# Another order of the outer products, transfers issued by ScalarE, GpSimd sums in the first layer norm, and fewer drains before evacuations

### What is the reference?

```python
def ffn(x, w1, b1, w2, b2):                  # w1: 1024 x 4096, w2: 4096 x 1024
    h = gelu(x @ w1 + b1)
    return h @ w2 + b2

x = x + 0.5 * ffn(layernorm(x))              # x: 4 x 4096 x 1024, float32
x = x + attn(layernorm(x))                   # RMS norm, in_w (x and gate), conv of 3 taps, pw_w,
                                             # forward and backward scan of 64 states, gate, out_w
x = x + 0.5 * ffn(layernorm(x))
```

### Which lines change?

- The outer products run in the order P1, P2, P5, P6, P7, P3, P4 in place of P1, P6, P5, P2, P7, P3, P4. In scheme H, P1 and P2 both go to result block (0,0); ScalarE copies P1's result to block (0,1) before P2 is added (80 new copies), and the activation of block (0,0) moves from i = 4 to i = 2. The activation of a unit's last block (1,0) is done as one block at the start of the next unit.
- T1 is made by GpSimd at i = 0 of its own unit, T2 by VectorE at i = 2; the weight sums S2 to S4 and their stores move by one to two outer products.
- The transfers of the background layer norms, of the residuals and of the results are issued by ScalarE in place of SyncE.
- The first layer norm (n1a) takes its mean from sums made by GpSimd and one matmul in place of eight; the squares of two column groups overlap in two buffers.
- The pieces of the background norms are spread over the steps by a table. The first load of the weights moves ahead of that of `pw_w`.
- No drain stands in front of the evacuations of the inner products P1, P6 and P4 (the first, fourth and sixth in `INNER`).

Transfers whose functions move unchanged from SyncE to ScalarE are left out of the diff.

```diff
-OUTER = ("P1", "P6", "P5", "P2", "P7", "P3", "P4")
+OUTER = ("P1", "P2", "P5", "P6", "P7", "P3", "P4")
...
-        HDEST = {0: (0, 0), 1: (0, 1), 2: (1, 1), 3: (0, 0), 4: (1, 0), 5: (0, 1), 6: (1, 0)}
-        HFROM = {1: (0, 0), 4: (0, 1)}
+        E_AT = {"P1": 0, "P6": 1, "P5": 2, "P2": 3, "P7": 4, "P3": 5, "P4": 6}
+
+        def e_blk(name):
+            return E0 + E_AT[name] * EB
+
+
+        HDEST = {"P1": (0, 0), "P2": (0, 0), "P5": (1, 1), "P6": (0, 1), "P7": (1, 0), "P3": (0, 1), "P4": (1, 0)}
+        HFROM = ("P7",)
...
+            return U.c == 0 if U.scheme == "E" else OUTER[i] in ("P1", "P5")
...
+        PARTS = {"n1b": {1: (0,), 2: (1,), 3: (2,), 5: (3,), 6: (4,)},
+                 "n2a": {1: (0,), 2: (1,), 3: (2,), 4: (3,), 5: (4,), 6: (5,), 8: (6,), 9: (7,), 10: (8,), 11: (9,), 12: (10,)},
+                 "n2b": {0: (0, 1), 1: (2, 3), 2: (4, 5), 3: (6, 7), 4: (8, 9), 5: (10,)},
+                 "n3b": {0: (0,), 1: (1,), 2: (2,), 3: (3,), 4: (4,)}}
+        PARTS["n3a"] = PARTS["n1b"]
+        ROOTS = {"n1b": 2, "n3a": 2, "n2a": 5, "n2b": 1, "n3b": 0}
+
+        def norm_parts(u, i, j):
+
+            s = step_no(u, i, j)
+            return [(name, q, k) for (name, q), x in NM_AT.items() for k in PARTS[name].get(s - step_no(*x), ())]
+
+        def norm_roots(u, i, j):
+            s = step_no(u, i, j)
+            return [nq for nq, x in NM_AT.items() if s - step_no(*x) == ROOTS[nq[0]]]
+
+
+        BY_PE = ("n1b", "n2b")
...
                 elif i == 0:
                     store_s(u, 1, U.q[2])
-                    store_s(u, 2, U.q[3])
+                elif i == 1:
                     store_s(u, 3, U.q[1])
-                    load_w(u, 3)
                 elif i == 2:
+                    store_s(u, 2, U.q[0])
                     e.wait_ge(STS[0], at("STS0", u))
                     load_w(u, 6)
-                elif i >= 3 and u + 1 < NU:
+                else:
                     if U.gen and i == 4:
                         store_s(u, 4, U.q[3])
-                    if i < 6 or not UNITS[u + 1].gen:
+                    if u + 1 < NU:
                         head_loads(u + 1, i - 3)
...
-                    for name, q, k in back_jobs(7 * u + i):
-                        if k == 0:
-                            back_load(name, q)
-                        elif k == 8:
-                            back_store(name, q)
                     if u == 0 and i == 5:
...
-                o, a, b, op = {1: (2, 1, 2, ALU.add), 2: (3, 2, 0, ALU.subtract),
-                               3: (1, 0, 1, ALU.subtract), 4: (3, 0, 3, ALU.subtract)}[k]
+                o, a, b, op = {1: (2, 1, 2, ALU.add), 2: (0, 2, 0, ALU.subtract),
+                               3: (1, 0, 1, ALU.subtract), 4: (3, 3, 0, ALU.subtract)}[k]
                 if k == 1:
                     e.wait_ge(SLOT[q[1]], at("SLOT%d" % q[1], u, "A21"))
                     e.wait_ge(SLOT[q[2]], at("SLOT%d" % q[2], u, "A22"))
                 elif k == 2:
-                    e.wait_ge(SLOT[q[0]], at("SLOT%d" % q[0], u, 0))
-                    if u > 0:
-                        e.wait_ge(STEP, at("STEP", u - 1, 6, 6))
+                    e.wait_ge(STEP, at("STEP", u, 0, 6))
                 elif k == 4:
                     e.wait_ge(STEP, at("STEP", u, 1, 6))
-                    e.wait_ge(STS[1], at("STS1", u))
-                    e.wait_ge(SLOT[q[0]], at("SLOT%d" % q[0], u, 3))
...
-                    e.wait_ge(STEP, at("STEP", u, 1, 6))
+                    e.wait_ge(STEP, at("STEP", u, 3, 6))
                 elif which == "T3":
+                    e.wait_ge(VBG, at("VBG", "T2", u))
...
+            for q in range(4):
+                ln_sum("n1a", q, "xs")
+                e.drain()
...
-                if U.cold:
-                    t_big(u, "T1")
                 for i in range(7):
                     nu, ni = (u, i + 1) if i < 6 else (u + 1, 0)
                     more = nu < NU
                     made = more and UNITS[nu].gen
-                    if U.gen and i == 0:
+                    if i == 0:
+                        t_big(u, "T1")
+                    if U.gen and i == 1:
+                        S_sum(u, 3)
+                    if U.gen and i == 2:
                         S_sum(u, 2)
...
+                    if i == 3:
+                        t_big(u, "T3")
+                    if i == 5 if U.gen else i == 4:
+                        t_big(u, "T4")
...
-                    if U.gen and i == 0:
-                        S_sum(u, 3)
-                    if U.gen and i == 2:
+                    if U.gen and i == 3:
                         S_sum(u, 4)
+                    if i == 6 and made:
+                        S_sum(nu, 1)
...
+                if name == "n1a":
+                    T = tmp_of(name, q)
+                    e.wait_ge(ABG, at("ABG", "sq", name, q))
+                    for h in range(8):
+                        e.matmul(s2, ONES[:, :], pool[:, T + h * n:T + h * n + n], start=h == 0, stop=h == 7)
+                    e.wait_ge(BSUM, at("BSUM", "xs", name, q))
+                    e.matmul(m, ONES[:, :], sum_row(name, q, "xs"), start=True, stop=True
+                             ).then_inc(MISC, up("MISC", "stat", name, q))
+                elif name in BY_PE:
...
+            def transfers(u, i):
+
+                U = UNITS[u]
+                for name, q, k in back_jobs(7 * u + i):
+                    if k == 0:
+                        back_load(name, q)
+                    elif k == 8:
+                        back_store(name, q)
+                if u in FIN_U and i == 1:
+                    fin_load(u, 0)
+                if u in FIN_U and i == 3:
+                    fin_load(u, 1)
+                if u - 1 in FIN_U:
+                    if i == 0:
+                        fin_load(u - 1, 2)
+                        fin_store(u - 1, 0)
+                    elif i == 1:
+                        fin_load(u - 1, 3)
+                        fin_store(u - 1, 1)
+                    elif i == 2:
+                        fin_store(u - 1, 2)
+                        fin_store(u - 1, 3)
+                if U.kind == "out":
+                    if i == 1:
+                        out_load(u, 0)
+                    elif i == 4:
+                        out_load(u, 1)
+                        out_store(u, 0)
...
+            squares("n1a", 0)
+            squares("n1a", 1)
             for q in range(4):
-                squares("n1a", q)
                 mean2("n1a", q)
+                if q < 2:
+                    squares("n1a", q + 2)
                 roots("n1a", q)
...
+                    transfers(u, i)
+                    if u == 1 and i == 0:
                         e.wait_ge(SG, at("SG", 0))
-                    if U.scheme == "H" and i == 4:
-                        e.wait_ge(EVAC, at("EVAC", u, 3, 6))
+                    if U.scheme == "H" and i == 2:
+                        e.wait_ge(EVAC, at("EVAC", u, 1, 6))
                         result_block(U, 0, 0)
+                    if i == 0 and L is not None and L.scheme == "H" and not U.cold:
+                        e.wait_ge(EVAC, at("EVAC", u - 1, 6, 6))
+                        result_block(L, 1, 0)
                     if U.scheme == "H" and i == 6:
                         e.wait_ge(EVAC, at("EVAC", u, 5, 6))
                         result_block(U, 0, 1)
...
                             r, c = GOES[INNER[j]][0]
                             act(c_sub(U, i, r, c), ps_ap(step_no(u, i, j), U.n), AF.Identity
                                 ).then_inc(ACOPY, up("ACOPY", u, i, j))
-                        if i == 0 and j < 4 and L is not None and L.scheme == "H" and not U.cold:
-                            if j == 0:
-                                e.wait_ge(EVAC, at("EVAC", u - 1, 6, 6))
+
+                        if U.scheme == "H" and i == 0 and j in (5, 6):
+                            e.wait_ge(EVAC, at("EVAC", u, 0, 4 if j == 5 else 6))
+                            for r, c in ((0, 0), (0, 1)) if j == 5 else ((1, 1), (1, 0)):
                                 e.drain()
-                            op = result(L, 1, 0, j)
-                            if j == 3:
-                                op.then_inc(AFIN, up("AFIN", u - 1, 1, 0))
-                        if u in NEAR and (i, j) in ST_AT[NEAR[u]]:
-                            mean2(NEAR[u], ST_AT[NEAR[u]][(i, j)])
-                        if u in NEAR and (i, j) in SQ_AT[NEAR[u]]:
-                            squares(NEAR[u], SQ_AT[NEAR[u]][(i, j)])
-                        if u in NEAR:
-                            for q, (ni, nj) in enumerate(NM_AT[NEAR[u]]):
-                                if 7 * (i - ni) + j - nj == (2 if NEAR[u] == "n2b" else 0):
-                                    roots(NEAR[u], q)
-                        for name, q, k in back_jobs(7 * u + i):
-                            if k == 2 and j == 6:
-                                squares(name, q)
```

(137 more changed lines are left out.)

339 lines of the change are left out of this document (107 added, 232 removed).

### What does the profiler show before the change?

How to read it: one execution, slowest core, us unless ns; L and a number is a source line. 1 busy time by engine, 2 the same in 40 slices (tenths; PEclk the granted TensorE clock), 3 DMA queues, 4 the chain that set the end, 5 groups by cost and what they waited for, 6 DMA issues and landing times.

```text
span 3928.2 us, 49706 instructions; the slowest of 8 cores (3873.4 to 3928.2 us)
## 1 busy us (share of the span) xinstructions
PE 3531.3 (90%) x15136; PEld 2914.2 (74%) x15136; DVE 2767.2 (70%) x3538; ACT 536.9 (14%) x838; POOL 1372.6 (35%) x861
## 2 busy tenths in 40 slices
PE   5999999898898987988679988799999999999997
PEld 4867777677687775776565776688888878888886
DVE  4746768778865856767773787776777686576677
ACT  1211101000121101010120111121020111110011
POOL 2546665776222322312450364222222111221211
PEclk8999889999999998999899999899999999999999
DMA  4636355346666465565454356555555666555555
GB/s 143 197 116 186 110 185 176 139 168 209 201 195 172 151 179 136 162 173 189 136 179 156 119 193 196 188 182 193 188 175 175 216 200 205 177 172 173 174 174 174
DMA packets 258381, 680.56 MB, mean 173 GB/s; under 512 B 22224, under 2 KB 60112, under 8 KB 223056
## 3 DMA queue, kind: packets, MB, share of 16 engines
q1 hardware_dynamic: 258128, 677.38, 53.9%
HBM read 509.21 MB, written 168.08 MB: 172 GB/s over the span
## 4 chain that ended last, share of the span: by engine, by line
PE 67%; DVEq 11%; DVE 9%; DMA 6%; issue 3%; POOL 2%; POOLq 1%; ACT 0%; SPq 0%; ACTq 0%
PE ps L974 60%; DVEq L1293 8%; DVE pool L1186 6%; DMA pool<-w_subsums 4%; PE ps L930 2%; DVEq L1193 2%; DVE pool L1194 2%; PE pm L905 1%; PE pm L867 1%; POOLq L693 1%; POOL pool L740 1%; PE pm L870 1%; DVE pool L1202 1%; PE ps L945 1%; POOL pool L698 1%
## 5 line engine op out<-in xcount | busy, mean ns | idle before, releaser
L974 PE MATMUL ps<-pool 128*128 128x256 f32 (+1 forms) x14112 | 3247.4, 392 | 319.8 <-DVE pool L1186 171.0
L974 PEld LDWEIGHTS ps<-pool 128*128 128x128 f32 x14112 | 2726.0, 195 | 836.9 <-issue 403.5
L1186 DVE TENSOR_TENSOR pool<-ps,pool 128x512 f32<-128x512 f32 (+1 forms) x1776 | 1217.9, 698 | 915.7 <-PE ps L974 835.6
L740 POOL TENSOR_TENSOR pool<-pool 128x512 f32<-128x512 f32 (+1 forms) x432 | 614.9, 1455 | 1549.1 <-PE ps L974 1102.4
L1186 DVE TENSOR_TENSOR pool<-pool 128x512 f32<-128x512 f32 (+1 forms) x1152 | 1075.0, 942 | 46.1 <-POOL pool L740 20.7
L698 POOL TENSOR_TENSOR pool<-pool 128x512 f32<-128x512 f32 x280 | 389.4, 1394 | 442.4 <-PE ps L974 358.2
L1020 ACT ACTIVATE pool<-pool,smalls_s 128x512 f32<-128x512 f32 (+1 forms) x384 | 249.2, 717 | 1013.9 <-DVE pool L1194 728.3
L1020 ACT ACTIVATE pool<-ps 128x512 f32<-128x512 f32 (+2 forms) x275 | 165.2, 601 | 1512.5 <-PE ps L974 1481.4
L1194 DVE TENSOR_TENSOR pool<-pool 128x512 f32<-128x512 f32 (+4 forms) x340 | 299.9, 882 | 58.2 <-DMA pool<-x_fm 13.0
L720 POOL TENSOR_TENSOR pool<-pool 128x2048 f32<-128x2048 f32 x40 | 186.6, 4665 | 128.8 <-DMA pool<-w_raw 124.1
L1020 ACT ACT_TABLE_LOAD x33 | 42.3, 1283 | 344.5 <-DVE pool L1186 199.1
(11 more groups left out here) (50 smaller groups left out, 488.0 us busy)
## 6 DMA issues: line engine op xcount, KB each, us to landing
pool<-w_subsums SPq DMA_DIRECT2D x728, 256.0 KB, 3.0
pool<-w_raw SPq DMA_DIRECT2D x128, 1024.0 KB, 5.9
pool<-w_sums SPq DMA_DIRECT2D x104, 1024.0 KB, 5.4
w_subsums<-pool SPq DMA_DIRECT2D x280, 256.0 KB, 2.2
w_sums<-pool SPq DMA_DIRECT2D x40, 1024.0 KB, 7.3
pool<-x SPq DMA_DIRECT2D x12, 1024.0 KB, 7.8
pool<-x_fm SPq DMA_DIRECT2D x8, 1092.0 KB, 12.1
pool<-x_fm SPq DMA_DIRECT2D x8, 1024.0 KB, 9.1
```

The lines of the kernel that those rows point to most:

```text
L740: op = e.tensor_tensor(out=t_blk(dst, n, rr, cc), in0=b_sub(U, one[0], one[1], rr, cc), in1=other, op=ALU.subtract)
L974: mm = e.matmul(ps[:, mt, :], pool[:, w:w + 128], b[:, kt, :], start=kt == 0 and FRESH[name], stop=kt == 1 and LAST[name], skip_group_chec ...
L1186: return e.tensor_tensor(out=out, in0=i0, in1=i1, op=op)
```

### How long did it take before?

| what | value |
|---|---|
| device time, three runs | 3929.1, 4235.18, 4416.06 us |
| the profiled execution | 3929.76 us, its span 3928.2 us |
| spans of the eight cores | 3873.4 to 3928.2 us |
| mean granted TensorE clock of the slowest core | 0.955 |
| TensorE busy | 3531.3 us (90%), of it steps (L974, x14112) 3247.4 us |
| VectorE busy | 2767.2 us (70%), evacuations 698 ns each |
| ScalarE busy | 536.9 us (14%): result activations 717 ns, copies from PSUM 601 ns |
| GpSimd busy | 1372.6 us (35%) |
| chain that ended last | TensorE 67%, waits of VectorE's queue (drains) 11%, VectorE 9%, DMA 6% |
| stretch 3200 to 3700 us | TensorE busy 491.83 of 500 us, clock 1.00 |

### What was expected?

TensorE, busy 90% of the span, was taken as the bound, with its idle time to win. 30 + 60 + 30 + 35 - 20 = 135 us from 3,929 us gave 3,795 us, range 3,690 to 3,895 us.

### What happened to the run time?

Faster: a run takes 2.4% less time than it did.

| | before | after |
|---|---|---|
| device time, runs compared | 3924.6, 3929.1 us | 3824.93, 3826.51, 3834.78, 3837.17 us |
| ratio | 1 | 0.9756 (95% interval 0.9722 to 0.9789) |
| spans of the eight cores, profiled execution | 3873.4 to 3928.2 us | 3797.0 to 3823.4 us |
| mean granted TensorE clock, slowest core | 0.955 | 0.972 |

The change makes the kernel about 96 us faster (medians 3,926.9 and 3,830.7 us).

The account below looks back on a forecast made before the run.

Parts of the forecast that it names:

- the evacuations: VectorE's evacuations, holding TensorE 171.0 us in 132 waits: three of seven drains dropped and better spread norm parts win 35 us.
- The new order: Inside the units: P2 second and P6 fourth take away most of TensorE's 41.3 us of waits for GpSimd's weight sums, 30 us.
- take most of the 87.6 us of waits for sub-sums away, worth 60 us: Inside the units: layer-norm and residual transfers on ScalarE's queue free sub-sum loads queued behind other transfers on SyncE; 60 us.
- The opening: First layer norm: GpSimd sums and one matmul replace eight mean matmuls, and two column groups overlap; about 30 us.
- 20 us of costs: 20 H units: four activations stand before outer product 2's copies; with ScalarE's blocked waits on transfers, 20 us charged.
- The danger that the prediction named: ScalarE's in-order waits delay copies in H units and at large transfers: some 180 us, ending near 3,950 us; slower given 0.07.

### Why was the prediction right in direction and too large?

The kernel became faster, by 96 us (ratio 0.9756, interval 0.9722 to 0.9789); 135 us had been forecast, and 3,795 us where 3,830.65 us was measured. The range of 3,690 to 3,895 us held it. The gain is seven tenths of the forecast one, and the sum of the forecast does not hold term by term. The step that failed furthest is the evacuations: the prediction credited fewer drains and spread norm pieces with 35 us of TensorE's 171.0 us of waits for VectorE, and the waits grew to 191.6 us. The new order, credited with 30 us, turned waits for GpSimd into waits for VectorE and ScalarE. Both steps counted a wait that is taken away as time won, without asking what the same step waits for next.

**The main cause of the gain is the queue of the transfers: 33 to 37 us of the 79 that the change gained on the chip where both were measured.** With the transfers of norms, residuals and results issued by SyncE again and all else of the change kept, the kernel took 3,878.8 us at the median against 3,842.1 us for the full change on the same chip (ratios to the kernel before 0.9884 and 0.9800). That is 37 us by time and 33 us by the mean span of the eight cores over four executions each ("core mean" below); in the two profiled executions units 8 to 15 alone differ by 44 us. TensorE's waits for the loads of sub-sums were 72.5 us before, 72.3 us with the new order alone, 72.7 us with these transfers on SyncE, and 28 to 31 us with the full change (means of the cores), so of the parts that were taken back it is the transfers that decide them. The step "take most of the 87.6 us of waits for sub-sums away, worth 60 us" was right in its place and too large: on the slowest core the wait fell to 37.7 us, which is 50 us less, and the kernel gained 33 to 37 us by it. It gave two names to one thing, though, the queue of the DMAs and the stream of the engine that issues them. The loads were not held up on SyncE's instruction stream: one issued 2.1 us after two stores of 1,092 KB, and 10.3 us ahead of the wait, landed after 24.93 us, where the median is 2.9 us. It is the DMA queue that was shared.

**The opening, forecast at 30 us, gave at most 20.** The first step starts 29 us earlier, near the 30 us forecast. Unit 0 then takes 9 us more, because TensorE catches up with VectorE's norm of the last column groups (waits for it 14.5 us against 6.8 us with the old opening). This step counted an earlier start in full. Of the 20 us that are left after unit 0, the core means with the old opening put back show 13 us and the times 7 us; two runs, at 3,843.84 and 3,853.57 us, are too few to say more.

**The new order, forecast at 30 us less 20 us of costs, gave little.** With the order of the products and its sums alone the kernel came to 0.9988 of the time before (0.9970 to 1.0005). GpSimd's waits fell from 41.3 to 10.1 us, but VectorE's rose from 171.0 to 201.6 us (181.0 to 199.7 us by the means of the cores) and ScalarE's from nothing to 28.9 us. In the stretch of units 1 to 7, where GpSimd makes weight sums, TensorE's waits before are

```profile
PE ps L974 <- POOL pool L698: 39.3, 11, 8.0
PE ps L974 <- DVE pool L1186: 36.3, 33, 3.0
```

and after

```profile
PE ps L862 <- DVE pool L1238: 61.6, 38, 5.4
PE ps L862 <- ACT pool L904: 8.9, 4, 3.9
```

With the sums made in time, TensorE waited for other engines in the same units. The charge of 20 us for ScalarE's blocks and blocked waits was near (30.9 us of waits in 15 places). Its reasons were only partly right. The block of activations moved ahead of the copies costs nothing in units 29 to 34, which take 84.7 us each before and after. And the transfers hardly block ScalarE: the waits for it are 30.2 us in the change and 28.7 us with the transfers back on SyncE (means of the cores). The danger that the prediction named, up to 180 us of such waits, did not come.

**The evacuations, forecast at 35 us, are the step that was furthest off.** It credited the three dropped drains and the spread norm pieces with 35 of the 171.0 us. The wait did not fall, it rose to 191.6 us. With the drains put back the core mean rose by 12 us (ratio 0.9822, interval 0.9775 to 0.9869, which overlaps that of the change) and the wait by 9 us more (means of the cores), so the drains gave about 0.3%. The new order with the spread pieces, without the other parts, has 19 us more of this wait than the kernel before; whether the order or the pieces brought them, no run tells. VectorE's additions by the helper of evacuations and small sums show what else makes it late (minimum, median, maximum ns, kernel before):

```profile
L1186 DVE TENSOR_TENSOR pool<-ps,pool x1776: 678/692/731, 95.3 to 3913.6; 128x512 f32<-128x512 f32 x154, 128x546 f32<-128x546 f32 x44
L1186 DVE TENSOR_TENSOR pool<-pool x1152: 677/692/5079, 51.6 to 3902.6; 128x512 f32<-128x512 f32 x149, 128x546 f32<-128x546 f32 x43
```

An evacuation, which reads PSUM, never takes over 731 ns. A small sum, which reads SBUF twice, takes 692 ns at the median and up to 5,079 ns. The timeline of the changed kernel shows one of the long ones with what ran beside it:

```profile
536.88 4.81 POOL L592 TENSOR_TENSOR pool<-pool 128x2048 f32<-128x2048 f32 x1 [0.16 <-issue]
538.03 4.24 DVE L1238 TENSOR_TENSOR pool<-pool 128x546 f32<-128x546 f32 x1
```

It ends within 0.6 us of the weight sum of GpSimd (538.03 + 4.24 and 536.88 + 4.81). All 1,152 small sums together take 1,099.9 us in the changed kernel and 1,075.0 us before, against 797 us at the median length of 692 ns. So some 300 us of VectorE's time are stretch, as much after the change as before, and no drain takes them away. The stretch comes only beside GpSimd: in the kernel before (slowest core) 747 small sums ran while GpSimd had nothing running, and none of them took over 729 ns; 405 overlapped an instruction of GpSimd, took 1,412 ns on average, and 318 of them over 800 ns. Evacuations overlapped GpSimd 690 times and were not stretched. The changed kernel shows the same (742 alone, none over 729 ns; 410 beside GpSimd, 1,466 ns on average). No run moved GpSimd's work away, so what the kernel would gain by that stays open. The Trainium skill says on its page "GPSIMD Engine Reference", in its table of specifications, that GpSimd's SBUF interfaces are shared with VectorE and that VectorE's instructions with two SBUF inputs contend. The trace agrees, with 731 ns for one SBUF input at most and 5,079 ns for two.

**The clock was left out of the sum, and it is the smaller part.** The records show TensorE at the 1.2 GHz level mostly behind idle stretches, and in units 0 to 15 the granted clock fell short of full by 85 us in total before and by 47 us after (mean of the cores). Much of that falls on time in which TensorE waits anyway. What a faster clock gives back shows as a fall of TensorE's busy time for the same steps: 1,573 to 1,554 us in these units, 19 us. Its idle time fell from 204 to 154 us, 50 us. So of the 69 us gained there some 50 are waits and at most some 19 the clock.

**The parts add up only roughly.** By the core means over all executions that the comparisons use, the order alone gives 13 us, and undoing one part of the full change costs 33 us for the queue, 13 us for the opening and 12 us for the drains: 71 us, where the whole is 88 us on the second chip. The profiled executions alone give 18, 50, 21 and 13 us, 102 us of 97 to 99 us. What stays open is the 20 us that the new order loses in units 20 to 35 (1,430.7 against 1,410.6 us). Unit 20 alone takes 10 us more, and the matmuls and the reciprocal of a layer norm's last column group, in unit 19 before, now fall into it; no run moved them.

### What carries over to other kernels?

A load that a step waits for should not share a DMA queue with large background stores: look at its longest time to landing beside its median, and not only at what its issuing engine waits for. Before you count a wait as won, ask which engine was next to hold the same step, since the next engine can take over as soon as the first is relieved: here GpSimd's 41.3 us of waits went, and 20.6 us for VectorE and 30.9 us for ScalarE came. An earlier start is worth only as much as the work behind it can follow.

### What did the runs show of the hardware?

- One queue can make a 256 KB load land after 24.93 us instead of 2.9 us when two stores of 1,092 KB go ahead of it, and an issue take 5,993 ns instead of 320 ns. With a queue of their own for the stores no issue took over 390 ns, but a landing could still take 20.5 us. The loads then overtook the stores: one issued right behind a store landed after 16.0 us, the store after 31.7 us.
- An addition on VectorE with both inputs in SBUF stretched from 692 to 5,079 ns at most; it was never over 729 ns while GpSimd had nothing running. With one input in PSUM it stayed at 731 ns or less, beside GpSimd too.
- The granted clock fell short of full by 85 us in units 0 to 15 and by 47 us after the change, but TensorE's busy time for the same steps fell by only 19 us, since much of the low clock fell on time in which it waited anyway.
- On a chip that granted 0.80 to 0.91 of the clock throughout, the full change but for the drains took 4,288.44 us where the kernel before took 4,311.57 us, 0.5% less (medians).
